# Loading the first half of z by partitions over two issuing engines

## What was changed

The load of the columns and tiles 0 and 1 is split into partitions 0 to 63, issued by SyncE, and 64 to 127, issued by ScalarE; both count on the same semaphore, and the readers wait for 32 in place of 16. SyncE's second issue is the second half of z as before; the first pair's weights are issued by ScalarE, as its second. SyncE still issues the other weights after the second half has landed.

```diff
+TO_HALF = C_ALL + HTILES * D
+LOWER = P // 2
...
         @block.sync
         def _(sp):
-            to_half = C_ALL + HTILES * D
-            sp.dma_start(cols_z_sb[:, 0:to_half], cols_z[:, 0:to_half]).then_inc(s_z[0], 16)
-            sp.dma_start(cols_z_sb[:, to_half:], cols_z[:, to_half:]).then_inc(s_z[1], 16)
-            sp.dma_start(w_pair_sb[:, :, :].rearrange("p x d -> p (x d)"), w_first).then_inc(s_w_pair, 16)
+            sp.dma_start(cols_z_sb[0:LOWER, 0:TO_HALF], cols_z[0:LOWER, 0:TO_HALF]).then_inc(s_z[0], 16)
+            sp.dma_start(cols_z_sb[:, TO_HALF:], cols_z[:, TO_HALF:]).then_inc(s_z[1], 16)
             sp.wait_ge(s_z[1], 16)
...
         @block.scalar
         def _(act):
+            act.dma_start(cols_z_sb[LOWER:P, 0:TO_HALF], cols_z[LOWER:P, 0:TO_HALF]).then_inc(s_z[0], 16)
+            act.dma_start(w_pair_sb[:, :, :].rearrange("p x d -> p (x d)"), w_first).then_inc(s_w_pair, 16)
             skips_exact = act.mark_branch_hint_location()
-            act.wait_ge(s_z[0], 16)
+            act.wait_ge(s_z[0], 32)
             nc.scalar.activation(b_q[:, :], col_sb[:, C_BQ:C_BQ + 1 + NG], ACT.Copy, scale=GROW).then_inc(s_bias, 1)
...
             for i in range(2):
-                dve.wait_ge(s_z[i], 16)
+                dve.wait_ge(s_z[i], (32, 16)[i])
```

## The program it belongs to

```python
x = z                                   # (8, 512, 128) float32
xn = layernorm(x)                       # over the last axis
x = x + attn(xn, ln_w, ln_b, W_qkv, b_qkv, W_proj, b_proj) + ffn(xn, W_r, W_k, W_v, mu_r, mu_k)

def attn(z, ...):                       # 16 heads of 8 channels
    zn = layernorm(z) * ln_w + ln_b
    q, k, v = split(zn @ W_qkv + b_qkv)
    return z + softmax(q @ k.T / sqrt(8)) @ v @ W_proj + b_proj

def ffn(x, ...):                        # x_prev is x moved by one token
    r = sigmoid((mu_r * x + (1 - mu_r) * x_prev) @ W_r.T)
    k = (mu_k * x + (1 - mu_k) * x_prev) @ W_k.T
    return r * (square(relu(k)) @ W_v.T)
```

## Baseline

| | |
|---|---|
| time, median of 3 runs | 46.99 us (46.48 to 48.46) |
| the profiled execution | 46.99 us |
| its span on the slowest core (core 3) | 45.2 us |
| spans of the eight cores, 0 to 7 | 44.9, 44.9, 44.5, 45.2, 44.4, 45.1, 44.5, 44.5 us |
| busy on core 3: PE, ACT, DVE, POOL | 40.1, 33.7, 27.2, 17.4 us |
| chain of waits on core 3 | ACT 43%, PE 28%, DVE 10%, DMA 7% |
| granted TensorE clock, mean of each core | 0.993 to 1.000 |

### Profiler output for the unedited kernel

The page is one execution under the profiler, slowest core; times in us unless marked ns, Lnnn a source line. Parts: engine busy times, 40 slices in busy tenths (PEclk is TensorE's granted clock), DMA queues, the critical chain, the costliest instruction groups (busy, mean ns, idle before and its releaser), DMA issues.

```text
span 45.2 us, 887 instructions; the slowest of 8 cores (44.4 to 45.2 us)
## 1 busy us (share of the span) xinstructions
PE 40.1 (89%) x330; PEld 18.0 (40%) x330; DVE 27.2 (60%) x79; ACT 33.7 (75%) x32; POOL 17.4 (38%) x28
## 2 busy tenths in 40 slices
PE   3999579994999999999999999998999999899710
PEld 3999356552561212232220316427122224186300
DVE  0035977499869999549899867800920550199430
ACT  2810044569799999999999999999999999930400
POOL 3993450299999499900000029890000000000000
PEclk9999999999999999999999999999999999999999
DMA  0392368000000000000000000000000000000042
GB/s 0 95 188 71 36 212 198 19 0 0 0 0 0 0 15 0 0 0 0 0 7 0 0 0 0 0 0 0 0 15 0 0 0 0 0 0 0 0 171 61
DMA packets 1011, 1.23 MB, mean 27 GB/s; under 512 B 112, under 2 KB 880, under 8 KB 1008
## 3 DMA queue, kind: packets, MB, share of 16 engines
q1 hardware_dynamic: 1008, 1.19, 10.9%
HBM read 0.93 MB, written 0.26 MB: 26 GB/s over the span
## 4 chain that ended last, share of the span: by engine, by line
ACT 43%; PE 28%; DVE 10%; DMA 7%; issue 5%; POOL 2%; SPq 1%; DVEq 0%
ACT probs L385 39%; PE bank L469 13%; DMA cols_z_sb<-cols_z 7%; PE bank L454 4%; PE bank L535 3%; PE bank L532 2%; ACT probs L377 2%; DVE msa_T L765 2%; DVE o_T L652 2%; POOL rstd L321 2%; PE bank L422 2%; ACT gate L389 2%; PE bank L527 1%; PE bank L482 1%; DVE bn L674 1%
## 5 line engine op out<-in xcount | busy, mean ns | idle before, releaser
L385 ACT ACTIVATE probs<-bank 128x1536 f32<-128x1536 f32 (+2 forms) x20 | 25.8, 1418 | 0.3 <-PE bank L454 0.3
L469 PE MATMUL bank<-probs,v_sb 128*32 128x512 f32 (+1 forms) x128 | 16.0, 577 | 0.0
L454 PE MATMUL bank<-q_st,k_st 32*128 32x512 f16 (+1 forms) x60 | 7.6, 370 | 0.1
L454 PEld LDWEIGHTS bank<-q_st,k_st 32*128 32x128 f16 x60 | 2.0, 90 | 13.3 <-ACT probs L385 11.8
L652 DVE STREAM_TRANSPOSE o_T<-bank 128x512 f32<-128x512 f32 (+2 forms) x5 | 3.0, 601 | 6.9 <-PE bank L469 6.9
L517 PE MATMUL bank<-const-float32-0.0 128*128 128x128 f32 x22 | 4.7, 397 | 0.8 <-PEq L859 0.8
L517 PEld LDWEIGHTS bank<-const-float32-0.0 128*128 128x128 f32 x22 | 4.5, 311 | 0.7 <-issue 0.7
L349 POOL TENSOR_TENSOR k_act<-k_relu 128x512 f32<-128x512 f32 x1 | 1.0, 1039 | 7.7 <-DVE k_relu L748 7.7
L469 PEld LDWEIGHTS bank<-probs,v_sb 128*32 128x32 f32 x128 | 2.6, 108 | 3.4 <-issue 3.1
L367 ACT ACTIVATE zn_T<-bank,cols_z_sb 128x128 f32<-128x128 f32 x2 | 0.9, 458 | 3.3 <-PE bank L527 3.3
L674 DVE BATCH_NORM_STATS2 bn<-cols_z_sb 128x6 f32<-128x128 f32 x4 | 1.0, 285 | 3.6 <-DMA cols_z_sb<-cols_z 3.6
(11 more groups left out here) (83 smaller groups left out, 54.9 us busy)
## 6 DMA issues: line engine op xcount, KB each, us to landing
w_sb<-w_rest SPq DMA_DIRECT2D x1, 384.0 KB, 3.2
out<-y_sb SPq DMA_DIRECT2D x1, 192.0 KB, 1.9
cols_z_sb<-cols_z SPq DMA_DIRECT2D x1, 136.0 KB, 2.3
cols_z_sb<-cols_z SPq DMA_DIRECT2D x1, 128.0 KB, 3.3
w_pair_sb<-w_first SPq DMA_DIRECT2D x1, 128.0 KB, 3.3
row_sb<-rows SPq DMA_DIRECT2D x1, 128.0 KB, 3.7
out<-y_sb SPq DMA_DIRECT2D x1, 64.0 KB, 1.7
```

The source lines that it names most:

```text
L385: nc.scalar.activation(probs[:, at:at + n, wide], bank[:, first:first + n, wide], ACT.Exp, scale=EXP_SCALE, bias=-SHIFT).then_inc(s_probs, 1)
L454: mm = nc.tensor.matmul(bank[:, first + i, wide], k_st[own, g, tile(kt)], q_st[own, g, wide], start=True, stop=True)
L469: mm = nc.tensor.matmul(bank[CW * j:CW * (j + 1), at, wide], v_sb[:, kt, GH * g + j, :], probs[:, slot(GH * u + j), wide], start=kt == 0, ...
```

## Timing with the edit

The edit cost 4.5% of the run time.

The changed kernel takes 49.00 us (median of 5 runs, 48.92 to 50.05) against 46.99 us: the ratio is 1.0448, with a 95% interval of 1.0354 to 1.0543. It is slower.

What follows compares the result with a forecast made beforehand. The prediction took the loading of z as the bound; -0.2 to 0 from the issue, +0.2 to +0.4 from contention and 0 for the first half summed to about +0.1 us, so 47.1 us, range 46.4 to 48.0.

Steps and rivals of the forecast that it cites:

- one for one: From 9.77 ScalarE's exponentials follow nearly without a gap, so a shift of z moves the end by the same amount.
- Contention with the weights: Weights issued by ScalarE at about 1.15, beside the second half of z, may hold it up by 0.2 to 0.4 us.
- the issue's -0.2 to 0: SyncE's first issue, with half the partitions, may shrink from 0.38 us, starting the second half at most 0.2 us earlier.
- The first issue would shrink: SyncE's first issue, 0.38 us before, may take less with half the partitions; second half at most 0.2 us earlier.
- The first half, counted as 0: Loading the first half of z: 0.5 us of slack on the slowest core, so landing faster gains 0.
- The wait for z bounds the start: At the start all eight cores wait for the loading of z; on the slowest, its second half, 1.15 to 4.45.
- ScalarE's table load moved behind its issues: ScalarE's table load of 1.28 us moves behind its two issues, to about 1.6 to 2.9, still ahead of the data.
- The feared case of a table load ahead of the issues: ScalarE's issues begin only at 2.08, the first half's upper partitions land at 4.4 to 5.4, for 48.1 us.
- the slower outcome: Whole kernel slower by over 2%, given a chance of 0.20.

## Review

### Why the prediction was wrong

**The main cause.** The kernel became 2.0 us slower (46.99 to 49.00) through two things in a row. The second half of z landed 0.9 us later on the slowest core (5.34 in place of 4.45), and TensorE, which had run out of filler work (products of zeros) and sat idle for 1.99 us in wait of it, fell to half its clock for its first products, which cost another 1.1 us. The second is shown by widening the products of zeros that TensorE runs before z is there, with every load as in the change and no instruction added: 47.89 us, ratio 1.0196 in place of 1.0448. The remaining 0.9 us is the late z itself.

**TensorE's clock: the step that was missing.** The prediction carried a later z to the end one for one, and had no term for what the wait does to TensorE. In the changed kernel the clock was granted at 1.00 to about 7.4 us on the slowest core, then 0.50 to about 10.8, after an idle time of 1.99 us; on another core 1.51 us of idle time had the same end, while a third with 1.12 us kept 1.00. The idle time alone does not decide it: with the first load whole again and only the weights on ScalarE, a core idle for 1.65 us kept 1.00. In that stretch the work from the second half's statistics to the first exponentials took 6.37 us, before 5.29. The Trainium skill, page "TensorE: Matmul & The Clock Gate", section "What's actually happening", says that the clock is set by how busy TensorE has been recently; this trace agrees, with 0.50 granted behind 1.99 us of idle time. The kernel before with four products of zeros fewer took 48.45 us (ratio 1.0321) with its loads untouched: two of its cores fell to 0.50, and the six others had not yet risen from their first, slow level when the q products came. One for one was right only from the first exponentials on: they began 1.97 us later and the span grew by 2.0.

**Contention with the weights: right in kind, too small, and not alone.** The prediction gave it 0.2 to 0.4 us, by sharing bandwidth. (With the issue's -0.2 to 0 that makes 0 to +0.4, +0.2 in the middle and not the +0.1 it gave; against 2.0 us this is nothing.) Measured, the second half took 4.00 us from issue on the slowest core in place of 3.30. With the first half split by columns instead, so that all issues were as short and early as before, and the weights beside the second half, it took 3.98 us and the kernel 48.92 us; with the weights then put back third on SyncE, at most 3.5 us, and 47.19 and 47.42 us. So the weights beside it are a cause. Yet with the partition split kept and the weights held back until z had landed, it still took up to 4.0 us, and with the partition split and the weights third on SyncE up to 3.8. So the split by partitions does it alone too, as far as one profile of each can show. The prediction had no term for that.

**The first issue would shrink: wrong in sign.** It was to take less than 0.38 us for half the partitions and start the second half up to 0.2 us earlier. It took 0.55 us, and the second half started at 1.34 in place of 1.15. That is the 64-partition form and not two engines issuing at once: two issues of 128 partitions at the same moment took 0.38 and 0.40 us. It is worth 0.19 us of start, but not the loss: with issues short again in the split by columns the time was still 48.92 us.

**The first half, counted as 0.** It landed at 3.24 to 3.94 us in place of 2.87 to 3.28, its two parts one after the other: on the slowest core ScalarE's took 2.2 us from issue, SyncE's 2.9. On one core it mattered. There the second half was early, at 4.10, but the first came at 3.94 and its statistics held up the rest, TensorE was idle for 1.51 us, the clock fell, and the span was 46.8 us. Splitting the load over two engines gained nothing; the Trainium skill, page "DMA: Bandwidth & Descriptors", section "Issuing engines are not separate DMA queues", says that all of them run on the same 16 DMA engines and that issuing on several only saves time on the issuer. Here not even that was saved: SyncE's first issue took 0.55 us in place of 0.38, and the two parts landed 2.2 and 2.9 us after issue on the slowest core, where the whole had taken 2.3.

**What held.** The wait for z bounds the start; ScalarE's table load moved behind its issues (at 2.17 to 2.29 us and not at 1.6) and ended ahead of the data that its first work needs or at most 0.2 us behind it, off the chain. The feared case of a table load ahead of the issues (48.1 us) did not arise; the slower outcome came by another road.

**What stays open.** In nearly every profile, the kernel before too, some cores get the second half 2.1 to 2.8 us after issue and others 3.0 us or more. What makes a core late, and why both parts of the change make the late cases later without adding up, was not found. Nor was what, beside the idle time, decides whether the clock falls or rises too late: with the partition split and the weights third on SyncE, two cores ran their first q products at half speed (1.19 us) after only 0.80 and 1.20 us of idle time. As for how many cores are late, one profile of eight cores for each kernel is little. With the weights as ScalarE's first transfer no core took over 3.1 us and the kernel stood at 47.10 and 47.08 us (against 46.91 to 47.28), no gain.

### What to carry to other kernels

A wait ahead of the first matmuls has two prices, its length and the clock that it may cost behind it: look at the granted clock in the windows after the wait, and at the lengths of like products, on every core, before carrying a delay to the end one for one. Filler work on TensorE is sized to a wait, so a change that moves the wait must size it again, here by wider products (47.89 us) and not by more instructions (51.58 us). Splitting a small load over two issuing engines is judged by when its last part lands, and by what is now beside the next load on the path.

### What the runs showed that was not expected

- An issue of 64 partitions (68 KB) took 0.55 us, one of 128 partitions with 136 KB 0.38 us, and the second half's issue behind the first kind took 0.56 us in place of 0.42.
- The granted clock reads 1.00 from the start, also where TensorE works at its lower level: in the changed kernel the matmuls of the first products of zeros last 421 ns each on core 2, those after 4.0 us 273 to 275 ns, with 1.00 printed for both. The lengths of like products show the level there.
- Four more products of zeros (16 instructions as the profile counts them, matmuls and weight loads) put 4.8 us between the last work and the end of the span, in place of 1.6 us; as much work in wider products did not (the slowest core's span was 46.4 us).
